# Low part of the up weights in one subtraction, row numbers read one at a time, an early Silu, fewer warm-up products

### What is the reference?

```python
x = x + conv(ln_c(x))            # 3x3 depthwise, batch norm, relu, prune, 1x1, batch norm, relu, prune
t = to_tokens(x)                 # 12544 tokens of 128 values
n = ln_t(t)
top_vals, top_idx = top_k(n @ wg, 2)          # 2 of 16 experts for each token
w = softmax(top_vals)
for e in range(16):
    h = silu(n @ w0[e]) * (n @ w1[e])         # 128 -> 256
    out = out + dense_w[..., e:e + 1] * (h @ wo[e])   # 256 -> 128; dense_w holds w at top_idx
x = from_tokens(t + out)
```

### What was edited?

It has four parts. SyncE reads the row number of a tile just before that tile's load, for the first eight tiles, and the remaining four of the first round later, after its pad transfers; each of these reads is a load of one value with a check of its bounds. ScalarE applies Silu to one column at the end of the first stage, ahead of its pad transfers; the result `silu_set` is not read. VectorE makes the low part of a tile's up weights by one operation of 512 columns instead of four of 128. TensorE runs 38 warm-up products ahead of the table instead of 56.

```diff
+        silu_set = sb("silu_set", [P, 1])
...
-            at = load_table(mybir.EngineType.SP, 0, 0, False)
+            def row_number(u):
+                return sp.value_load(table[0:1, 0, u:u + 1], min_val=0, max_val=EXPERTS * REGION + (SPARE - 1) * PAIR)
+
+            at = []
             for u in range(EARLY):
+                at.append(row_number(u))
                 load(u, 0, u, False, at)
             sp.wait_ge(padat_done, 1)
             pad(sp, mybir.EngineType.SP, 0)
+            at += [row_number(u) for u in range(EARLY, SLOTS)]
...
             over_images(act, step)
+            a.activation(silu_set[:, :], eps[:, 0:1], ACT.Silu)
             act.wait_ge(padat_done, 1)
             pad(act, mybir.EngineType.Activation, EXPERTS // 2)
...
-                    for k in range(4):
-                        part = slice(k * P, (k + 1) * P)
-                        v.tensor_tensor(wup_lo[:, u % 2, part], weights[:, part], wup_hi[:, u % 2, part].bitcast(F32),
-                                        ALU.subtract)
+                    v.tensor_tensor(wup_lo[:, u % 2, :], weights, wup_hi[:, u % 2, :].bitcast(F32), ALU.subtract)
...
-            keep_busy(56, 0)
+            keep_busy(38, 0)
             pe.wait_ge(tbl_done, 1)
```

### What did one profiled run look like?

The page is one execution under the profiler, slowest core; times in us unless marked ns, Lnnn a source line. Parts: engine busy times, 40 slices in busy tenths (PEclk is TensorE's granted clock), DMA queues, the critical chain, the costliest instruction groups (busy, mean ns, idle before and its releaser), DMA issues.

```text
span 598.3 us, 14227 instructions
## 1 busy us (share of the span) xinstructions
PE 549.8 (92%) x4113; PEld 469.5 (78%) x4114; DVE 480.9 (80%) x1725; ACT 379.0 (63%) x1047; POOL 422.7 (71%) x443
## 2 busy tenths in 40 slices
PE   8899998989898988768899999999999999999993
PEld 6566555555555555557899999999999999999992
DVE  4599999999999999967677777778787878787784
ACT  3266665666666655441677777777777777777761
POOL 4007777777777777777777777777777777777775
PEclk9999999999999999989999999999999999999998
DMA  6699211111111111113743333363756565555576
GB/s 163 195 307 352 70 54 56 49 49 53 52 51 53 49 49 54 55 52 124 198 121 107 109 101 100 106 202 106 229 151 204 153 197 168 171 195 159 175 271 210
DMA packets 50935, 79.59 MB, mean 133 GB/s; under 512 B 13425, under 2 KB 34929, under 8 KB 50769
## 3 DMA queue, kind: packets, MB, share of 16 engines
q1 hardware_dynamic: 33040, 49.26, 27.6%
q0 software_dynamic: 13504, 27.88, 13.9%
q10 hardware_dynamic: 4352, 1.99, 1.3%
HBM read 40.69 MB, written 38.41 MB: 132 GB/s over the span
## 4 chain that ended last, share of the span: by engine, by line
PE 56%; DVE 28%; issue 8%; ACT 3%; DMA 1%; POOL 1%; DVEq 1%; SPq 1%; POOLq 0%
PE pair L1264 27%; PE pair L1274 16%; DVE acc_x L743 7%; PE pair L1145 4%; PE pair L1257 4%; ACT h L556 3%; DVE mk L760 3%; DVE mk L750 2%; DVE idx L790 2%; PE pair L1136 2%; DVE xpad L727 2%; DVE top L786 2%; PE pair L1237 1%; DVE acc_x L767 1%; DVE hot L798 1%
## 5 line engine op out<-in xcount | busy, mean ns | idle before, releaser
L491 POOL DMA_INDIRECT sent<-rows,slot x192 | 190.2, 990 | 96.8 <-issue 54.9
L507 POOL DMA_INDIRECT result<-yb,acc_x x154 | 152.0, 987 | 49.1 <-issue 41.6
L1264 PE MATMUL pair<-xT_hi,wup_hi 128*128 128x256 f32 x452 | 136.7, 302 | 0.0
L1058 DVE TENSOR_TENSOR acc_x<-xpad,pair 128x512 f32<-128x512 f32 x113 | 77.7, 687 | 63.9 <-ACT xpad L662 62.4
L1264 PE MATMUL pair<-xT_hi,wup_lo 128*128 128x256 f32 x452 | 127.7, 282 | 0.0
L1264 PE MATMUL pair<-xT_lo,wup_hi 128*128 128x256 f32 x452 | 127.6, 282 | 0.0
L1136 PE MATMUL pair<-xpad,tap_diag 128*128 128x392 f32 x320 | 113.4, 501 | 11.2 <-DVE xpad L727 11.2
L1274 PE MATMUL pair<-wo_sb,acc_x 128*128 x904 | 119.0, 274 | 0.1
L1274 PEld LDWEIGHTS pair<-wo_sb,acc_x 128*128 128x128 f32 x904 | 110.3, 191 | 0.3 <-issue 0.3
L1051 DVE TENSOR_TENSOR wup_lo<-w,wup_hi 128x128 fp32r<-128x128 f32 x452 | 102.0, 289 | 3.9 <-ACT wup_hi L646 3.5
L662 ACT ACTIVATE xpad<-pair 128x512 f32<-128x512 f32 x113 | 67.5, 597 | 55.7 <-PE pair L1264 55.2
(11 more groups left out here) (196 smaller groups left out, 824.0 us busy)
## 6 DMA issues: line engine op xcount, KB each, us to landing
rows<-result SPq DMA_DIRECT2D x14, 768.0 KB
acc_x<-sent SPq DMA_DIRECT2D x77, 130.0 KB, 2.1
xres<-in_x SPq DMA_DIRECT2D x16, 392.0 KB, 3.7
padrow<-sent SPq DMA_DIRECT2D x36, 130.0 KB, 2.2
w<-in_L_ffn_w SPq DMA_DIRECT2D x2, 2048.0 KB, 12.6
out_x<-h SPq DMA_DIRECT2D x5, 768.0 KB
sent<-rows,slot POOLq DMA_INDIRECT x192
result<-yb,acc_x POOLq DMA_INDIRECT x154, 2.4
```

The costliest lines, as they stand in the source:

```text
L491: g.indirect_dma_start(out=sent, out_offset=bass.IndirectOffsetOnAxis(ap=to[:, t, c:c + 1], axis=0), in_=from_[:, t, c, :], in_offset=None ...
L507: g.indirect_dma_start(out=result, out_offset=bass.IndirectOffsetOnAxis(ap=xd[v][:, h, P + 1:P + 2].bitcast(I32), axis=0), in_=yb[v][:, h, ...
L1058: v.tensor_tensor(hh[:, (u - 1) % 2, :], sg[:, (u - 1) % 2, :], upP[(u - 1) % 2][:, 1, :], ALU.mult).then_inc(h_done, 1)
L1264: ins = t_.matmul(upP[k][:, c // 2, c % 2 * PAIR:(c % 2 + 1) * PAIR], wp[:, k, chunk], xp[:, k, :, :].rearrange("p h n -> p (h n)"), start ...
```

### How long did it take before?

| what | value |
|---|---|
| time, median of 3 runs | 601.51 us (601.17 to 602.5) |
| the profiled execution's own time | 600.16 us |
| its span | 598.3 us |
| busy in the span: TensorE, VectorE, ScalarE, GpSimd | 92%, 80%, 63%, 71% |
| last table copy of VectorE ends (L983) | 282.46 us |
| read of row numbers by SyncE for the first loads (L315), in the chain | 282.49 us, 0.96 us long |
| 56 warm-up products of TensorE (L1089) | 281.06 us, 3.30 us long |
| first load of a tile, from issue to landing, in the chain | 283.64 us, 2.26 us long |
| first transposes of TensorE (L1257) | 285.95 us, after 1.59 us idle |
| addition of VectorE over 128x768 (L997) | 0.95 us |

### What did the forecast say?

The prediction took TensorE to bound the kernel from 300 us on, with all pairs moving with the pair stage's start. Gains of 0.40 + 0.40 = 0.8 us off 601.51 gave 600.7 us, range 599.7 to 602.5.

### Faster or slower?

The edit cost 0.62% of the run time.

The kernel became slower: 603.52 us (median of 12 runs, 602.59 to 605.48) against 600.55 us before (12 runs beside them). The ratio is 1.0062, with a 95% interval of 1.0049 to 1.0076. The forecast was 600.7 us, in a range of 599.7 to 602.5. The profiled execution took 602.59 us, with a span of 600.8 us.

What follows compares the result with a forecast made beforehand.

Steps and rivals of the forecast that it cites:

- forecast gain of 0.8 us: Whole kernel: 0.40 us from a sooner first transfer plus 0.40 from a sooner Silu, off the measured 601.51 us.
- that engine already waits, so it brings nothing in the steady loop: Steady pair loop: the single 512-column subtraction saves VectorE time (0.90 us to 0.65 to 0.70), but the kernel gains nothing.
- TensorE sets the pace: From 300 us to the last pair tiles: TensorE bounds the kernel, busy 59.85 of 60 us, VectorE 48.49.
- The gain at the start: Start of pair stage: first transfer about 0.40 us sooner, earlier Silu table 0.3 to 0.5; all later pairs move along.
- The strongest way to slower: Before the first pairs: TensorE idles 2.25 us, clock halves for 4 to 6, losing 2 to 3: 603.2; any slowdown 0.15.

### Why was the prediction wrong?

The prediction was 600.7 us with a chance of 0.15 for slower; the kernel took 603.52 us and was 0.62% slower. The forecast gain of 0.8 us was counted from 601.51 us, the median of three runs; twelve runs beside the changed kernel gave 600.55.

**The main cause.** The single subtraction of 512 columns, not the rest of the change, made the kernel slower. Alone in the kernel before it gave 604.5 us (ratio 1.0072, 1.0049 to 1.0096); with four subtractions put back and the rest of the change kept, the kernel took 601.25 us. It reads two operands from SBUF, and a GpSimd scatter that starts early in it ends 0.84 us after its end: mostly 1.4 us instead of 0.97. GpSimd has two scatters for each pair tile, 226 in all, each with 0.97 us and 0.30 us between two, which makes 287 of the 293 us from its first to its last scatter in the kernel before. It has nothing to spare, so the lengthened scatters (227.8 us in sum, 222.2 before) arrive at the end.

The Trainium skill, page "SBUF — State Buffer", section "Who interferes with whom", says that a VectorE instruction with two SBUF inputs contends with a GpSimd instruction that reads SBUF. The traces agree: the 19 scatters of the changed kernel that begin 0.1 to 0.45 us into the single subtraction take 1.38 us in the mean, and those within operations of the same engine that read one operand from PSUM take 0.97 us. The same page of the Trainium skill, section "SBUF: two separate sides", adds that whichever starts first gets the shared ports for the whole instruction. The traces show this for the subtraction alone: 93 of the 113 subtractions of the changed kernel begin within a scatter or send and take 0.68 to 0.69 us all the same, so a scatter does not hold VectorE up to its own end.

**The step that failed: "that engine already waits, so it brings nothing in the steady loop".** The prediction let the single subtraction save time on VectorE, which waits anyway, and change nothing else. That VectorE gets time back was right (0.69 us for one operation, 0.90 for four, and the estimate of 0.65 to 0.70 was met). That nothing else hangs on how it is cut was wrong: the term that stood at nothing cost 4.5 us with 56 warm-up products (604.12 us with one subtraction, 599.64 with four) and 2.3 us with 38 (603.52 against 601.25). Pieces let a waiting scatter in at the end of each, and with the length of a piece goes the wait: a scatter takes at most 1.16 us behind pieces of 128 columns, 1.22 behind pieces of 256, up to 1.48 behind one of 512. The total does not follow so simply: with two pieces of 256 columns in the kernel before, which then took 601.51 us, the scatters still add up to 227.7 us, since more of them are lengthened.

**"TensorE sets the pace" was half of it.** TensorE was busy for 59.85 of 60 us from 400 to 460 us, but the row that was read for it also had 48 GpSimd instructions in those 60 us, one per 1.25 us, at 0.97 + 0.30 us each. GpSimd ran without a pause as well. Its busy time of 45.67 us hid that, since the 0.30 us ahead of each scatter do not count as busy. After the change the last tile left TensorE and ScalarE 0.8 us sooner than before, and the last scatter ended 4.0 us later.

**The gain at the start, 0.40 us from a sooner first transfer and 0.40 us from a sooner Silu, was mis-sized.** With only the single reads and the early Silu the kernel took 599.64 us, ratio 0.9999 (0.9987 to 1.0010). The first transfer left at most 0.26 us sooner, not 0.40, as the first single read lasted 0.47 us in the chain and not 0.26 to 0.36. The second left 1.16 us behind the first, not 0.5, and the second tile became what TensorE waits for (its transposes start at 287.55 us, where they had started at 287.34). The up products of the first pair then end at 289.39 us instead of 289.17, so Silu, no longer behind its table load, starts at 289.43, where it had started at 289.47, and the pairs gained 0.04 us.

**The strongest way to slower, 603.2 us by the clock, came about as a mechanism and not as the cause.** TensorE idled 2.47 us instead of 1.59 and was granted 0.50 from 286.0 to 289.4 us: 3.4 us, where 4 to 6 were forecast. But with 56 warm-up products and a clock of 1.00 in that stretch the changed kernel took 604.12 us all the same. Only with four subtractions does the fall show: 601.25 us with 38 warm-up products against 599.64 with 56, so at most some 1.6 us, where 2 to 3 were forecast. That the forecast's figure of 603.2 lies close to the measured 603.52 is chance.

### What carries over to other kernels?

Count the instructions of an engine in a window, not only its busy time: 48 scatters at a start-to-start distance of 1.27 us fill 60 us, though the busy column says 45.67. Before VectorE operations are merged, see whether they read two operands from SBUF while GpSimd starts scatters: four short pieces cost VectorE 0.2 us more here, but a scatter waits for one piece alone, and only with pieces of 128 columns did the scatters keep their sum of 222.2 us. And when one load of many values becomes a load per transfer, look at the distance to the second transfer too, not only at how much sooner the first one leaves.

### What did the runs show of the hardware?

A scatter that begins within a VectorE operation on two SBUF operands, and early enough to be lengthened, ends at a fixed distance from it: 0.83 to 0.85 us after the operation's end, for the subtraction of 512 columns (0.68 us long) as well as for the sum of two SBUF rows of 768 columns (0.95 us long, scatters of up to 1.73 us). The kernel before had this already, in few places: its longest scatter of 1.72 us met such a sum. The scatters and the pairs keep step, so that the same meeting comes back; from 410 to 550 us of the changed kernel the long scatters come in threes, 5.5 us apart.

Which of the two is lengthened turns on a few hundredths of a microsecond. With the single subtraction alone, a scatter that began 0.06 us into it took 1.48 us. One send of the changed kernel began 0.04 us into a subtraction: it kept its usual length, 0.96 us, and the subtraction took 0.76 us instead of 0.69:

```profile
284.45 0.76 DVE L1056 TENSOR_TENSOR wup_lo<-w,wup_hi 128x512 fp32r<-128x512 f32 x1 [1.23 <-ACT wup_hi L653]
...
284.49 0.96 POOL L497 DMA_INDIRECT sent<-rows,slot  x1 [0.30 <-issue]
```

TensorE's clock stayed at 1.00 (2.4 GHz) in the kernel before, after 56 warm-up products (3.30 us) and 1.59 us of idling. It fell to 0.50 (1.2 GHz) for 3.4 us in the two kernels with 38 warm-up products (2.3 us) that were read for it, after 2.44 and 2.47 us of idling. Fewer products and longer idling came together here, so which of the two counts is not separated.
